# Cross-attention on Trainium2: the row maxima turned by one fp32r matmul, keys first at the start, and the last pair's work in parts

### Which function is being tuned?

```python
Q = (hidden_states @ Wq.T + bq).reshape(B, L, NH, HD)      # B=32, L=56, NH=32, HD=16
K = (vision_features @ Wk.T + bk).reshape(B, Vn, NH, HD)   # Vn=1500
Vv = (vision_features @ Wv.T + bv).reshape(B, Vn, NH, HD)
scores = jnp.einsum('blhd,bvhd->bhlv', Q, K) / np.sqrt(HD).astype(np.float32)
scores = jnp.where(mask, scores, -jnp.inf)
attn = jax.nn.softmax(scores, axis=-1)
ctx = jnp.einsum('bhlv,bvhd->blhd', attn, Vv).reshape(B, L, H)
x = hidden_states + ctx @ Wo.T + bo
mu = jnp.mean(x, axis=-1, keepdims=True)
var = jnp.mean(jnp.square(x - mu), axis=-1, keepdims=True)
return (x - mu) / jnp.sqrt(var + 1e-05) * ln_g + ln_b
```

### What does the change do?

- The three columns of m3 and a copy of the identity are fp32r, so turning them is one fp32r matmul instead of a plain fp32 one, and its output goes to partitions 0 to 2 of the bank instead of 96 to 98.
- At the start the keys of the first stage are projected ahead of most of the values. The context pieces are loaded ahead of x and Wq, VectorE splits one more piece and GpSimd one less, GpSimd sets the constant rows of qt and kk, and the key loads are issued ahead of the query loads. The work that fills TensorE during the first four pairs is cut at slightly other places.
- At the end the products with the values of the last stage's pairs 0 to 2 run together, one output product moves behind the last turn, and the last pair's products and sums go in three parts, each after its own exponential.

```diff
+        m3 = sb("m3", [P, 2, 3], F32R)
+        ident_r = sb("ident_r", [P, PW], F32R)
...
-        LO_V = (0, 3, 5)
+        LO_V = (0, 1, 3, 5)
 
         def low_split(b, i):
             if b == 0:
                 if i in LO_V:
                     return c_lo_ready_v, LO_V.index(i) + 1
-                return c_lo_ready, (1, 2, 4).index(i) + 1
-            return c_lo_ready, 3 + (b - 1) * NP + i + 1
+                return c_lo_ready, (2, 4).index(i) + 1
+            return c_lo_ready, 2 + (b - 1) * NP + i + 1
 
 
         def parts(t):
             if t == 0:
-                return ("k", 0), ("v", 0), ("v", 1), ("k", 1), ("v", 2), ("k", 2)
+                return ("k", 0), ("k", 1), ("v", 0), ("k", 2), ("v", 1), ("v", 2)
...
+            load_piece(0, 2)
             sp.dma_start(wv_raw[:, 0], wvT[:, 0]).then_inc(wv_loaded[0], 16)
-            load_piece(0, 2)
             load_piece(0, 3)
+            load_piece(0, 4)
+            sp.dma_start(mask_i, maskT).then_inc(mask_loaded, 16)
+            load_piece(0, 5)
             sp.dma_start(x_raw, xT).then_inc(x_loaded, 16)
             sp.dma_start(wq_raw, wqT.rearrange("p (k n) -> p k n", k=KT)).then_inc(wq_loaded, 16)
-            sp.dma_start(mask_i, maskT).then_inc(mask_loaded, 16)
-            load_piece(0, 4)
-            load_piece(0, 5)
             sp.dma_start(wk_raw[:, 1:NG], wkT[:, 1:NG]).then_inc(wk_loaded[1], 16)
             sp.dma_start(wv_raw[:, 1], wvT[:, 1]).then_inc(wv_loaded[1], 16)
             sp.wait_ge(mask_ready, 1)
-            sp.wait_ge(consts_set, 1)
+            sp.wait_ge(rows_set, 1)
             sp.dma_start(kk[100:100 + B, 0].bitcast(F32), mask_bias).then_inc(mask_loaded, 16)
             for j in range(NJ):
                 sp.dma_start(kk[KR:KR + 1, j].bitcast(F32), mask_bias[0:1]).then_inc(mask_row_loaded[j], 16)
-            sp.wait_ge(q_lo_ready, NG)
-            load_queries(0)
             sp.wait_ge(mask_loaded, 32)
             for j in range(NJ):
                 load_keys(0, j)
+            sp.wait_ge(q_lo_ready, NG)
...
                 if t == 0:
...
                 pe.wait_ge(max_ready, u + 1)
-                nc.tensor.matmul(ps_rows[KR:KR + 3, 0, 0:PW], m3[0:PW, u % 2], ident[0:PW, 0:PW],
-                                 start=True, stop=True, skip_group_check=True).then_inc(max_turned, 1)
+                nc.tensor.matmul(ps_rows[0:3, 0, 0:PW], m3[0:PW, u % 2], ident_r[0:PW],
+                                 start=True, stop=True).then_inc(max_turned, 1)
...
+            def times_v_group(t, j, i):
+
+                pe.wait_ge(exp_done, (t * NJ + j) * NSH + i + 1)
+                at = t % NG * P + 32 * j
+                for c in range(i * SH, (i + 1) * SH):
+                    nc.tensor.matmul(
+                        ps_o[32 * j:32 * j + 32, 0:PW], v_sb[0:SC, c, at:at + 32],
+                        p_ring[0:SC, (t * NJ + j) % NPR, c],
+                        start=(c == 0), stop=(c == NCH - 1), skip_group_check=True)
+
             def denominators(t):
-                pe.wait_ge(sum_ready, (t + 1) * NJ)
-                for j in range(NJ):
+                if t == LAST:
+
+                    for i in range(NSH):
+                        pe.wait_ge(sum_ready, t * NJ + 4 + i)
+                        mm = nc.tensor.matmul(
+                            ps_o[96:P, PW:2 * PW], ones[0:SC, 0:32],
+                            p_sum[0:SC, t % 2, 3] if i == 0 else p_sum[0:SC, (t + 1) % 2, i],
+                            start=(i == 0), stop=(i == NSH - 1), skip_group_check=True)
+                pe.wait_ge(sum_ready, t * NJ + 3 if t == LAST else (t + 1) * NJ)
+                for j in range(NJ - 1 if t == LAST else NJ):
                     mm = nc.tensor.matmul(
                         ps_o[32 * j:32 * j + 32, PW:2 * PW], ones[0:SC, 0:32],
                         p_sum[0:SC, t % 2, j], start=True, stop=True, skip_group_check=True)
...
+            project_k(0, 0)
+            project_k(0, 1)
+            project_v(0, 0, 8)
+            project_k(0, 2)
+            project_v(0, 8, 16)
+            project_q()
+            project_v(0, 16, 24)
+
+
             pe.wait_ge(consts_set, 1)
-            pe.wait_ge(consts_loaded, 16)
-            project_k(0, 0)
-            project_v(0, 0, 16)
-            project_k(0, 1)
-            project_v(0, 16, 24)
-            project_q()
-            project_k(0, 2)
-
-
+            pe.wait_ge(ident_ready, 1)
             project_k(1, 0)
-            project_k(1, 1, range(0, 1))
             score_rows(0)
-            project_k(1, 1, range(1, 4))
+            project_k(1, 1)
+            turn_max(0)
             project_k(1, 2, range(0, 1))
-            turn_max(0)
-            project_k(1, 2, range(1, 2))
             score_keys(0, 0)
             score_keys(0, 1)
-            project_k(1, 2, range(2, 3))
+            project_k(1, 2, range(1, 2))
             score_keys(0, 2)
             score_rows(1)
-            project_k(1, 2, range(3, 4))
-            project_v(1, 0, 5)
+            project_k(1, 2, range(2, 4))
+            project_v(1, 0, 4)
             turn_max(1)
-            project_v(1, 5, 7)
+            project_v(1, 4, 6)
...
@@ -597,14 +618,14 @@
             out_product(1, 1)
             score_keys(u + 2, 2)
             score_rows(u + 3)
+            times_v(LAST, range(0, 3))
+            turn_max(u + 3)
             out_product(1, 2)
-            times_v(LAST, range(0, 2))
-            turn_max(u + 3)
-            times_v(LAST, range(2, 3))
             score_keys(u + 3, 0)
             score_keys(u + 3, 1)
             score_keys(u + 3, 2)
-            times_v(LAST, range(3, 4))
+            for i in range(NSH):
+                times_v_group(LAST, 3, i)
             denominators(LAST)
             out_product(1, 3)
...
-                nc.scalar.copy(qt[KR:KR + 3, t % 2, j], ps_rows[KR:KR + 3, 0, 0:PW].rearrange(
+                nc.scalar.copy(qt[KR:KR + 3, t % 2, j], ps_rows[0:3, 0, 0:PW].rearrange(
...
             split_wk_hi(0)
             split_hi(0, 0)
             split_hi(0, 1)
+            split_hi(0, 2)
+            split_wv_hi(0)
+            split_hi(0, 3)
             act.wait_ge(consts_loaded, 16)
-            split_wv_hi(0)
-            split_hi(0, 2)
             evict_k_hi(0, 0)
-            split_hi(0, 3)
+            split_hi(0, 4)
+            split_hi(0, 5)
+            evict_k_hi(0, 1)
             evict_v(0, 0)
+            evict_k_hi(0, 2)
             evict_v(0, 1)
-            evict_k_hi(0, 1)
-            split_hi(0, 4)
-            evict_v(0, 2)
-            split_hi(0, 5)
             for g in range(NG):
                 act.wait_ge(q_raw_ready, g + 1)
                 nc.scalar.copy(q_nat[:, 0, g], q_raw[:, g].rearrange("p (b l) -> p b l", b=B)).then_inc(q_hi_ready, 1)
             split_wk_hi(1)
-            evict_k_hi(0, 2)
             split_wv_hi(1)
+            evict_v(0, 2)
...
-                nc.vector.tensor_scalar(hi.bitcast(F32R), m, FLOOR, None, ALU.max).then_inc(max_hi_ready, 1)
+                nc.vector.tensor_scalar(hi, m, FLOOR, None, ALU.max).then_inc(max_hi_ready, 1)
                 dve.wait_ge(max_hi_ready, u + 1)
-                nc.vector.scalar_tensor_tensor(out=m3[0:PW, u % 2, 2:3], in0=m, scalar=FLOOR, in1=hi,
+                nc.vector.scalar_tensor_tensor(out=m3[0:PW, u % 2, 2:3], in0=m, scalar=FLOOR, in1=hi.bitcast(F32),
...
+            def part_sum(u, i):
+                t, j = divmod(u, NJ)
+                dve.wait_ge(exp_done, u * NSH + i + 1)
+                if i == 1:
+                    dve.wait_ge(pv_done, t)
+                to = p_sum[0:SC, t % 2, j] if i == 0 else p_sum[0:SC, (t + 1) % 2, i]
+                nc.vector.tensor_reduce(to, p_ring[0:SC, u % NPR, i * SH:(i + 1) * SH].rearrange("p c n -> p n c"),
                                         AX.X, ALU.add).then_inc(sum_ready, 1)
...
-            nc.vector.memset(m3[:, :, :], 1.0)
-            nc.vector.memset(qt[KR:KR + 3, :, :, :, :].bitcast(F32), 1.0)
-            nc.vector.memset(kk[KR:KR + 3, :, :].bitcast(F32), -1.0).then_inc(consts_set, 1)
+            nc.vector.memset(m3[:, :, :].bitcast(F32), 1.0).then_inc(consts_set, 1)
             split_wk_lo(0)
             split_lo(0)
+            split_lo(1)
             split_wv_lo(0)
+            split_lo(3)
             dve.wait_ge(consts_loaded, 16)
             evict_k_lo(0, 0)
...
-            split_lo(3)
+            nc.vector.tensor_copy(ident_r[:, :], ident[:, 0:PW]).then_inc(ident_ready, 1)
+            split_lo(5)
             dve.wait_ge(mask_loaded, 16)
             nc.vector.tensor_scalar(mask_bias, mask_i, 0, MASKED, ALU.is_equal, ALU.mult).then_inc(mask_ready, 1)
             evict_k_lo(0, 1)
+            evict_k_lo(0, 2)
...
-            split_lo(5)
...
-            evict_k_lo(0, 2)
...
-            chunk_sum(u + 3)
+            for i in range(NSH):
+                part_sum(u + 3, i)
...
-            split_lo(0, 1)
```

(50 more changed lines are left out.)

### Where does the old version spend its time?

The page is one execution under the profiler, slowest core; times in us unless marked ns, Lnnn a source line. Parts: engine busy times, 40 slices in busy tenths (PEclk is TensorE's granted clock), DMA queues, the critical chain, the costliest instruction groups (busy, mean ns, idle before and its releaser), DMA issues.

```text
span 537.7 us, 10642 instructions; the slowest of 8 cores (533.7 to 537.7 us)
## 1 busy us (share of the span) xinstructions
PE 499.6 (93%) x4528; PEld 430.4 (80%) x4528; DVE 370.7 (69%) x400; ACT 201.7 (38%) x390; POOL 65.8 (12%) x44
## 2 busy tenths in 40 slices
PE   0984599999999999999999999999999999999993
PEld 0973488888989798988889798989888888978772
DVE  7241268767687776769676777767786767688685
ACT  4241124235543333345433333354533333333331
POOL 2111000003330000004400000023400000010001
PEclk9996679999999999999999999999999999999996
DMA  7906644073815643254806452546617670616101
GB/s 228 271 13 130 178 87 88 6 169 102 181 31 116 174 95 79 60 130 111 189 1 144 148 129 44 113 86 146 143 24 165 142 171 3 137 37 145 49 2 34
DMA packets 22207, 57.80 MB, mean 107 GB/s; under 512 B 11080, under 2 KB 11208, under 8 KB 21904
## 3 DMA queue, kind: packets, MB, share of 16 engines
q1 hardware_dynamic: 22160, 57.12, 45.3%
HBM read 18.28 MB, written 0.46 MB: 35 GB/s over the span
## 4 chain that ended last, share of the span: by engine, by line
PE 83%; DVE 5%; DMA 5%; SPq 4%; issue 1%; ACT 1%; POOL 0%; ACTq 0%; DVEq 0%
PE ps_keys L399 14%; PE ps_o L416 8%; PE ps_rows L379 8%; PE ps_v L360 6%; PE ps_k L338 6%; PE ps_v L361 5%; PE ps_v L362 5%; PE ps_k L339 5%; PE ps_k L340 5%; DMA kk_sb<-k_hi_sb 3%; PE ps_k L360 3%; PE ps_rows L385 3%; PE ps_v L338 3%; PE ps_k L362 3%; PE ps_k L361 3%; PE ps_v L340 2%
## 5 line engine op out<-in xcount | busy, mean ns | idle before, releaser
L799 DVE TENSOR_REDUCE m_raw_sb<-ps_rows 112x1 f32<-112x1500 f32 x64 | 110.1, 1721 | 111.2 <-PE ps_rows L379 111.2
L811 DVE TENSOR_REDUCE p_sum_sb<-p_ring_sb 125x112 f32<-125x1344 f32 x64 | 160.6, 2510 | 1.6 <-ACT p_ring_sb L657 1.6
L657 ACT ACTIVATE p_ring_sb<-ps_keys 125x448 f32<-125x448 f32 x192 | 97.7, 545 | 74.2 <-PE ps_keys L399 74.1
L399 PEld LDWEIGHTS ps_keys<-qt_sb,kk_sb 99*125 99x125 f32 x768 | 99.9, 190 | 10.5 <-ACT p_ring_sb L657 4.4
L399 PE MATMUL ps_keys<-qt_sb,kk_sb 99*125 99x112 f32 x768 | 101.8, 269 | 1.3 <-ACT p_ring_sb L657 1.1
L360 PE MATMUL ps_v<-wv_hi_sb,c_hi_sb 128*125 128x256 f32 x248 | 75.4, 304 | 0.0
L361 PE MATMUL ps_v<-wv_lo_sb,c_hi_sb 128*125 128x256 f32 x248 | 70.3, 284 | 0.0
L362 PE MATMUL ps_v<-wv_hi_sb,c_lo_sb 128*125 128x256 f32 x248 | 70.1, 283 | 0.0
L338 PE MATMUL ps_k<-c_hi_sb,wk_hi_sb 128*128 128x500 f32 x124 | 53.7, 433 | 16.7 <-POOL c_lo_sb L945 12.3
L379 PE MATMUL ps_rows<-kk_sb,qt_sb 97*112 97x500 f32 x192 | 55.9, 400 | 7.1 <-DMA kk_sb<-k_hi_sb 7.1
L647 ACT CAST qt_sb<-ps_rows 3x112 fp32r<-3x112 f32 x64 | 15.6, 244 | 114.8 <-PE ps_rows L385 114.8
(11 more groups left out here) (74 smaller groups left out, 639.6 us busy)
## 6 DMA issues: line engine op xcount, KB each, us to landing
kk_sb<-k_hi_sb SPq DMA_DIRECT2D x128, 187.5 KB, 3.4
raw_sb<-ctxT SPq DMA_DIRECT2D x24, 500.0 KB, 6.5
kk_sb<-k_lo_sb SPq DMA_DIRECT2D x64, 187.5 KB, 3.4
q_sb<-q_nat_sb SPq DMA_DIRECT2D x48, 28.0 KB, 1.9
p_ring_sb<-wvT SPq DMA_DIRECT2D x2, 512.0 KB, 10.2
p_ring_sb<-wqT SPq DMA_DIRECT2D x1, 1024.0 KB, 9.1
wo_out_sb<-woT SPq DMA_DIRECT2D x1, 1024.0 KB, 7.6
p_ring_sb<-wkT SPq DMA_DIRECT2D x1, 768.0 KB, 11.7
```

The source lines that it names most:

```text
L399: mm = nc.tensor.matmul(ps_keys[n % 2][0:SC, c * PW:(c + 1) * PW], kk[0:KR + 3, j, at:at + SC], q, start=True, stop=True)
L657: nc.scalar.activation(p_ring[0:SC, u % NPR, i * SH:(i + 1) * SH], ps_keys[n % 2][0:SC, 0:SH * PW].rearrange("p (c n) -> p c n", c=SH), AC ...
L799: nc.vector.tensor_reduce(m, ps_rows[0:PW, :, 0:SQ], AX.XY, ALU.max).then_inc(raw_max_ready, 1)
L811: nc.vector.tensor_reduce(p_sum[0:SC, t % 2, j], p_ring[0:SC, u % NPR].rearrange("p c n -> p n c"), AX.X, ALU.add).then_inc(sum_ready, 1)
```

### How fast was the old version?

| what | value |
|---|---|
| median of 3 runs (lowest, highest) | 540.32 us (539.5, 541.71) |
| the profiled execution: its time, its span | 539.52 us, 537.7 us |
| spans of the 8 cores | 533.7 to 537.7 us |
| busy: TensorE, VectorE, ScalarE, GpSimd | 499.6, 370.7, 201.7, 65.8 us |
| the chain that ended last, by engine | TensorE 83%, VectorE 5%, DMA 5%, DMA issue 4% |
| 110 to 500 us: TensorE, VectorE busy, granted clock | 388.16, 290.60 us, 1.00 |
| 30 to 40, 40 to 50, 50 to 60 us: TensorE busy, clock | 8.14 at 1.00; 3.48 at 0.78; 5.34 at 0.67 |
| 60 to 70, 70 to 80 us: TensorE busy, clock | 8.66 at 0.50; 9.94 at 0.85 |
| 510 to 520, 520 to 530 us: TensorE busy, clock | 10.00 at 1.00; 7.20 at 0.83 |
| chain: four `score_keys` matmuls of 112 columns | 0.38 us |
| chain: a projection's first matmul after them, and its like | 0.18 us, 0.12 us |

### What was predicted before the run?

TensorE was taken to bound the middle, busy for 388.16 of 390 us. From 540.3 us, 14 for the middle, 10 for the start and 2.5 for the end were subtracted, giving 514 us, range 507 to 524.

### What happened to the run time?

The kernel now needs 3.3% less time.

The changed kernel took 522.04 us (520.95 to 524.53) against 539.96 us of the kernel before, measured beside it (539.5 to 541.71). The ratio is 0.967, 95% interval 0.963 to 0.971: 3.3% or 17.9 us faster. The forecast was 514 us with a range of 507 to 524.

What follows compares the result with a forecast made beforehand.

Steps and rivals of the forecast that it cites:

- The middle: From 110 to 500 us: 0.3 us from 48 turns, 0.1 us from 16, sum 16 us, of which 14 taken.
- The start: Keys projected and loaded first: scores at about 48.5 us, turn at about 53 us, earlier return to 2.4 GHz; 10 us.
- The handing back: In the middle, VectorE, busy for 75%, may return a little of the gain: 14 us taken of 16.
- The end: After the last turn: joined head products, products in parts, less two more sum matmuls; 2.5 us gained.
- The merged products: At the end, the third head's product of 2.14 us alone joins the first two, costing about 0.4 us more there.
- the products in parts: At the end, products in parts start about 0.6 us earlier; two more sum matmuls take some back.
- The rival: VectorE's reductions pace the middle and absorb the turns; key projection starves, the clock drops: 543.5 us; slower 0.03.

### Why the prediction had the sum of the middle, and was wrong about the start

The forecast was 26 us less, and 17.9 came. The main cause of the gain is the type of the turn's matmul. With the fp32r turn alone the kernel took 525.78 us against 540.43, 14.65 us less; with everything but that type changed it took 534.25 us, and the type then took off another 12.2 us, to 522.04. The destination partitions play no part: a plain fp32 turn onto partitions 0 to 2 held the chain for 0.28 us, and the next matmul for 0.31 us, as it did onto partitions 96 to 98.

- **The middle: 14 us were forecast, as 0.3 us from 48 turns and 0.1 us from the 16 behind plain-fp32 products, less a little handed back.** Between the first four pairs and the last one, the median core went from 427.1 to 413.1 us, 14.0 us. The sum held, but by two misses that cancel, which is luck. A turn gave more: the chain lost 0.28 us and then 0.19 us of resume, 0.47 us, and now loses 0.06 and 0.05 us. Turns behind plain-fp32 products gave 0.2 us, as the turn's piece and the projection's resume both shrank (0.20 and 0.42 us before, 0.14 and 0.28 us after). So an ordinary stage went from 29.1-29.2 to 27.9 us, 1.2 us where I had 1.0.

  The handing back was larger than a little, and not by VectorE. In the three stages in which a new batch's context comes in, the time stayed near 29.3 us (29.3, 29.8 and 29.3 before). On core 0 the last key copy was issued while a 500 KB context piece was still landing and took 5.28 us to land itself; ScalarE's eviction stood behind it for 2.36 us, the exponentials behind that, and TensorE for 1.33 us. In the kernel before, the same eviction waited for 0.69 us and TensorE not at all. With that piece loaded a pair earlier TensorE's wait was 0.17 us and the three stages were 2.8 us shorter in sum; the kernel took 519.72 us, which its interval does not set apart from 522.04.

  On the slowest core of the profiled execution (core 2) the first of these stages took 33.0 us: TensorE's hole was 1.37 us there, hardly longer than on core 0, but the clock fell to 1.2 GHz (granted 0.50) for nearly 7 us behind it. This stage makes 3.7 of the 4.5 us by which this core is behind the median core (520.4 against 515.9 us). The sums of core 2 by stretch (length; busy time of TensorE, weight loads, VectorE, ScalarE and GpSimd, with instructions; granted clock; DMA share; GB/s):

```profile
148.00:150.00 2.00, 0.77 (x4) 0.77 (x5) 0.74 (x1) 1.55 (x3) 0.83 (x1) 0.84 0.00 0
150.00:152.00 2.00, 2.00 (x7) 1.61 (x7) 0.00 (x0) 0.54 (x1) 0.00 (x0) 0.50 0.00 0
152.00:154.00 2.00, 2.00 (x6) 1.12 (x4) 1.11 (x1) 0.00 (x0) 0.00 (x0) 0.50 0.00 0
154.00:156.00 2.00, 2.00 (x45) 1.97 (x48) 1.93 (x5) 0.68 (x1) 0.00 (x0) 0.50 0.00 0
```

- **The start: 10 us were forecast, and this step failed.** It said that scores would come at about 48.5 us, that no eviction would then be in the way, that the turn would come at about 53 us, and that the clock would recover. On the median core the first score matmul moved from 49.6 to 50.4 us, the first turn only from 62.0 to 59.5 us, and the end of the first four pairs from 86.0 to 83.3 us: 2.7 us where 10 were forecast. With the fp32r turn alone that end was at 85.8 us, so the new order at the start gave 2.5 us. Two things were overlooked.

  First, the twelve query loads cannot be issued before the twelve key loads ahead of them on the same queue are: the queries' low halves were ready at 38.3 us, the issues began at 40.46 and took 8.31 us, so the scores gained nothing (before, the same issues began at 38.12 and took 7.71 us). This is read from the traces; the order of the issues was not run by itself.

  Second, the eviction of the next keys no longer waits for a DMA, but it waits for twelve projection matmuls which the change puts whole between the scores and the turn. At 1.2 GHz they took from 52.76 to 57.6 us; VectorE, which works in program order, took the eviction at 58.41 us and the maximum only at 59.06 us, though its scores had been there since 53 us; TensorE stood for 3.55 us. The clock had just come back (granted 0.70 in 56 to 58 us, 1.00 in 58 to 60), and after this hole it fell again (0.50 in 62 to 70 us).

  With the maximum moved ahead of that eviction and nothing else, the kernel took 513.9 us, 8.1 us less: the first turn came at 55.4 us on the median core, 5.9 us behind the first score matmul instead of 9.2, TensorE was at 2.4 GHz through 60 to 70 us, and the first four pairs ended at 75.8 us, 10.2 us sooner than in the kernel before. That one place in VectorE's order is worth as much as the 8 us by which the result missed 514 us.
- **The price of the low clock.** In the changed kernel the matmuls of 500 columns between scores and turn started every 0.42 us at granted 0.50, and later ones of the same shape start every 0.22 to 0.23 us at 1.00. The Trainium skill's page "TensorE: Matmul & The Clock Gate", section "Wait — 56ns, not 53.3ns?", has the start-to-start time as the columns divided by 1.2 GHz while the array is cold, which is 417 ns for 500 columns as an estimate. With its 0.42 us the trace agrees.
- **The end: 2.5 us were forecast.** From the last pair's score matmuls to the end of the span, the median core went from 21.5 to 20.1 us, 1.4 us, and the slowest core from 23.0 to 20.0 us. With the fp32r turn alone the stretch was 22.2 us, so the new order gave 2.0 us and the turn took 0.6 us back, which the forecast did not have; why it does is open. The merged products did what was expected: the score product with the maximum subtracted starts 0.56 us behind the last turn instead of 2.4 us. But the products in parts then stopped being what the last sums wait for. VectorE's three part sums (2.56 us) begin at 507.52 us, behind the sum of the pair before, and TensorE's last sum products wait for them. The end was not run by itself.
- **The rival, a slower kernel of 543.5 us with VectorE pacing the middle, fell.** Ordinary stages shortened by 1.2 us, and the pieces that the turns lost in the chain add up to 1.3 us a stage (three of 0.36 and one of 0.20).
- **The sum.** The 17.9 us measured are 12.2 us from the type of the turn in this kernel, and about 6 us from start and end together (6.2 us with the plain turn, 540.43 to 534.25). On top of the fp32r turn, start and end took off 3.7 us (525.78 to 522.04). The gap of 2.5 us between the two is in the time of the slowest core and no larger than the intervals leave open (1.4 to 2.2 us to either side for each of the three kernels). As the mean of the eight cores' spans in the profiled executions, start and end took off 5.4 us with the plain turn and 5.0 us with the fp32r turn, so there the parts add.

Of the plain turn's price, the Trainium skill's page "FP8 and Floating Point Precision", section "TensorE Precision Notes", says that true FP32 makes four passes through the array, and that reduced-precision FP32 reads the four-byte value and truncates it to FP22. The trace shows the plain turn as two records and 0.28 us of the chain, and the fp32r turn as one record and 0.06 us; no run here shows the passes or the truncation.

### What carries over to other kernels?

A small matmul of another type between long fp32r ones costs more than its own time, so count the chain of waits through the next matmul as well. When a wait is taken away at the head of an in-order engine's queue, look up what the instruction at that place waits for next, before counting on what stands behind it. And price a hole in TensorE's work together with the low clock that can follow it: here a 3.5 us hole was worth 8 us.

### What did the runs show of the hardware?

- A plain fp32 turn of 112 columns held TensorE's chain for 0.28 us and slowed the next fp32r matmul from 0.12 to 0.31 us; as fp32r the two are 0.06 and 0.17 us, where the next matmul's like takes 0.12 us. The partitions that the output goes to made no difference.
- A wait of 3.55 us for the first turn was followed by a granted clock of 0.53 over the next ten microseconds, and without it the clock was 1.00 there. Shorter holes did not decide it: in the first stage with new context one of 1.33 us left the clock at 1.00 on core 0, while core 2 fell to 0.50 for nearly 7 us after one of 1.37 us.
- A key copy issued while a 500 KB context load was still landing took 5.28 us to land, and 4.13 us when that load had been issued 2.4 us earlier and had landed before.
